# Three block products for the complex product across the edge in a graph convolution, with TensorE's sums dealt out between the pairs' weights

## The edit

TensorE makes seven blocks of 64 weights per column in place of six: across the edge there are three, combined from the two when the weights are set up. The features get a third part, the sum of the two across components, which TensorE sums directly from the turned inputs in six more matmuls of 112 columns. Per pair one multiplication of 384 elements replaces two of 256, and two sums (512 and 384 elements) replace one of 1024. At the group's end there are four products in place of three, and four matmuls; the fourth vector is the sum of the frame's two across vectors, held in `relv`. The sums for the next group are dealt out in three lots, after pairs 4, 5 and 6.

```diff
-        *prods, turned_out = rooms(bufB, 9 * T, *[(2, 8 * MM)] * 3, (3, U, MULT, 3))
+        *prods, turned_out = rooms(bufB, 9 * T, *[(2, R_ALL)] * 3, (4, U, MULT, 3))
...
-                    mm(ps[:, 2 * ((k // 2 + par) % 3) + k % 2, 0:R_DIM], hid[s][:, c * P:(c + 1) * P], w2c_sb[:],
+                    mm(ps[:, 2 * ((k // 2 + par) % 3) + k % 2, 0:R_ALL], hid[s][:, c * P:(c + 1) * P], w2c_sb[:],
                        start=True, stop=True).then_inc(r_ready, 1)
...
-            def sum_in(i):
-                pe.wait_ge(turned_in_ready, 3 * i + 3)
-                for k in range(3):
-                    ins = mm(turned_ps, id_sb[:], turned_in.rearrange("p (f i) -> p f i", i=3)[:, :, k],
-                             start=k == 0, stop=k == 2)
-                ins.then_inc(turned_in_summed, 1)
+            def sum_in(i, lots=range(3)):
+                for lot in lots:
+                    if lot == 0:
+                        pe.wait_ge(turned_in_ready, 3 * i + 3)
+                        for k in range(3):
+                            mm(turned_ps, id_sb[:], turned_in.rearrange("p (f i) -> p f i", i=3)[:, :, k],
+                               start=k == 0, stop=k == 2)
+                        continue
+                    across = turned_in.rearrange("p (c m v i) -> p c m v i", c=U, m=3, i=3)[:, :, lot]
+                    for k in range(3):
+                        ins = mm(across_ps, id_sb[:], across[:, :, :, k], start=lot == 1 and k == 0, stop=lot == 2 and k == 2)
+                    if lot == 2:
+                        ins.then_inc(turned_in_summed, 1)
 
             def sum_out(i):
-                pe.wait_ge(turned_out_ready, 3 * i + 3)
-                for m in range(3):
-                    ins = mm(out_ps, id_sb[:], turned_out[:, m * UV:(m + 1) * UV], start=m == 0, stop=m == 2)
+                pe.wait_ge(turned_out_ready, 4 * i + 4)
+                for m in range(4):
+                    ins = mm(out_ps, id_sb[:], turned_out[:, m * UV:(m + 1) * UV], start=m == 0, stop=m == 3)
                 ins.then_inc(turned_out_summed, 1)
 
             def conv_group(i, par):
-                weights(i, par, range(6, 10))
-                sum_in(i + 1)
-                weights(i, par, range(10, U))
+
+                for lot in range(3):
+                    weights(i, par, range(8 + 2 * lot - 2 * (lot == 0), 10 + 2 * lot))
+                    sum_in(i + 1, (lot,))
...
-                A(feats[par][:, :, 4 * MULT:FW], by_col[:, :, MULT:2 * MULT], ACT.Copy, scale=-1.0)
+                A(feats[par][:, :, 4 * MULT:FW], across_ps.rearrange("p (c f) -> p c f", c=U), ACT.Copy)
...
+                    sym, turn = w2_x[:, :, 2, :], w2_x[:, :, 1, :]
+                    link(V.tensor_tensor(w2_x[:, :, 0, :], turn, sym, ALU.subtract))
+                    link(V.scalar_tensor_tensor(out=turn, in0=turn, scalar=-1.0, in1=sym, op0=ALU.mult, op1=ALU.subtract))
...
+            link(V.tensor_tensor(relv[:], frame[:, :, 1], frame[:, :, 2], ALU.add))
...
-                    V.tensor_tensor(turned_5[:, :, m], xg[:, :, MULT:D].rearrange("p j (v i) -> p j v i", i=3),
+                    V.tensor_tensor(turned_5[:, :, -m % 3], xg[:, :, MULT:D].rearrange("p j (v i) -> p j v i", i=3),
...
-                    for o in range(2):
-                        multiplied[q] = note(V.tensor_tensor(
-                            prods[q % 3][:, :, (4 + 2 * o) * MM:(6 + 2 * o) * MM].rearrange("p c (u f) -> p c u f", u=MULT),
-                            rr[:, :, 4 * MM:R_DIM].rearrange("p c (u f) -> p c u f", u=MULT),
-                            f[:, :, (2 + o) * MULT:(4 + o) * MULT].unsqueeze(2).to_broadcast([P, 2, MULT, 2 * MULT]),
-                            ALU.mult))
+                    multiplied[q] = note(V.tensor_tensor(
+                        prods[q % 3][:, :, 4 * MM:R_ALL].rearrange("p c (u f) -> p c u f", u=MULT),
+                        rr[:, :, 4 * MM:R_ALL].rearrange("p c (u f) -> p c u f", u=MULT),
+                        f[:, :, 2 * MULT:FW].unsqueeze(2).to_broadcast([P, 2, MULT, 3 * MULT]), ALU.mult))
...
+                    note(V.tensor_reduce(
+                        sums[h][:, 2 * q:2 * q + 2, 0:2 * MULT],
+                        prods[q % 3][:, :, 0:4 * MM].rearrange("p c (k f) -> p c k f", f=2 * MULT), AX.X, ALU.add))
                     summed[q] = note(V.tensor_reduce(
-                        sums[h][:, 2 * q:2 * q + 2].rearrange("p c m u -> p c (m u)"),
-                        prods[q % 3].rearrange("p c (k f) -> p c k f", f=2 * MULT), AX.X, ALU.add))
+                        sums[h][:, 2 * q:2 * q + 2, 2 * MULT:5 * MULT],
+                        prods[q % 3][:, :, 4 * MM:R_ALL].rearrange("p c (k f) -> p c k f", f=MULT), AX.X, ALU.add))
...
-                for m in range(3):
-                    V.tensor_tensor(out_5[:, m], sums[h][:, :, 1 + m, :].unsqueeze(3).to_broadcast([P, U, MULT, 3]),
-                                    frame[:, bass.ds(group * U, U)][:, :, m, :].unsqueeze(2).to_broadcast([P, U, MULT, 3]),
-                                    ALU.mult).then_inc(turned_out_ready, 1)
+
+                fr = frame[:, bass.ds(group * U, U)]
+                by_u = sums[h][:, :, 2 * MULT:5 * MULT].rearrange("p c (u x) -> p c u x", x=3)
+                for m, (value, vector) in enumerate((
+                        (sums[h][:, :, MULT:2 * MULT], fr[:, :, 0, :]), (by_u[:, :, :, 0], fr[:, :, 1, :]),
+                        (by_u[:, :, :, 1], fr[:, :, 2, :]), (by_u[:, :, :, 2], relv[:, bass.ds(group * U, U), :]))):
+                    V.tensor_tensor(out_5[:, m], value.unsqueeze(3).to_broadcast([P, U, MULT, 3]),
+                                    vector.unsqueeze(2).to_broadcast([P, U, MULT, 3]), ALU.mult).then_inc(turned_out_ready, 1)
```

More of the change, by code:

```diff
@@ L300, in gnn_kernel @@
         w2_sb = sb("w2_sb", [HID + 1, R_DIM])
-        w2c_sb = sb("w2c_sb", [P, R_DIM])
+        w2c_sb = sb("w2c_sb", [P, 7 * MULT * MULT])
         b1_sb = sb("b1_sb", [HID, 1])
@@ L341, in gnn_kernel @@
         feats = [t.rearrange("p (c f) -> p c f", f=FW) for t in feats]
-        sums = [t.rearrange("p (c m u) -> p c m u", c=U, u=MULT)
-                for t in rooms(ring_rows[:].rearrange("p h r -> p (h r)"), 0, *[(U, 4, MULT)] * 2)]
-        *prods, turned_out = rooms(bufB, 9 * T, *[(2, 8 * MM)] * 3, (3, U, MULT, 3))
+        sums = [t.rearrange("p (c k) -> p c k", c=U)
+                for t in (*rooms(ring_rows[:].rearrange("p h r -> p (h r)"), 0, (U, 5, MULT)),
+                          *rooms(bufN, 4 * C7 * P + U * (2 * FW + 9 * MULT), (U, 5, MULT)))]
+        R_ALL = 7 * MM
+        *prods, turned_out = rooms(bufB, 9 * T, *[(2, R_ALL)] * 3, (4, U, MULT, 3))
         prods = [t.rearrange("p (c k) -> p c k", c=2) for t in prods]
         UV = U * 3 * MULT
-        turned_ps, out_ps = ps[:, 6, 0:UV], ps[:, 7, 0:UV]
+        turned_ps, across_ps, out_ps = ps[:, 6, 0:UV], ps[:, 6, UV:UV + U * MULT], ps[:, 7, 0:UV]
         DW = NB * D
@@ L1197, in conv_out @@
                 out_c = A_dj[:, :, bass.ds(i * U, U)]
-                A(out_c[:, 0:MULT, :].rearrange("p u c -> p c u"), sums[par][:, :, 0, :], ACT.Copy)
+                A(out_c[:, 0:MULT, :].rearrange("p u c -> p c u"), sums[par][:, :, 0:MULT], ACT.Copy)
                 A(out_c[:, MULT:D, :].rearrange("p w c -> p c w"), out_ps.rearrange("p (c w) -> p c w", c=U),
@@ L1442, in beside @@
                     w2_m = w2c_sb[0:HID + 1, 0:4 * MULT * MULT].rearrange("p (c u t v) -> p c u t v", c=2, u=MULT, t=2)
-                    w2_x = w2c_sb[0:HID + 1, 4 * MULT * MULT:R_DIM].rearrange("p (u t v) -> p u t v", u=MULT, t=2)
+                    w2_x = w2c_sb[0:HID + 1, 4 * MULT * MULT:R_ALL].rearrange("p (u x v) -> p u x v", u=MULT, x=3)
                     link(V.tensor_scalar(w2_m[:, 0, :, 0, :], w2_l[0], norm[0] * w000 * y0, None, ALU.mult))
@@ L1447, in beside @@
                     link(V.tensor_scalar(w2_x[:, :, 1, :], w2_k[:, :, :, 1], f_turn, None, ALU.mult))
-                    for dest, f in ((w2_m[:, 1, :, 1, :], f_along), (w2_x[:, :, 0, :], f_across)):
+                    for dest, f in ((w2_m[:, 1, :, 1, :], f_along), (w2_x[:, :, 2, :], f_across)):
                         link(V.tensor_scalar(dest, w2_k[:, :, :, 2], f, None, ALU.mult))
@@ L2137, in _ @@
             turned_5 = turned_in.rearrange("p (c m v i) -> p c m v i", c=U, m=3, i=3)
-            out_5 = turned_out.rearrange("p (m c u i) -> p m c u i", m=3, c=U, i=3)
+            out_5 = turned_out.rearrange("p (m c u i) -> p m c u i", m=4, c=U, i=3)
             dve.sem_inc(r_used, U // 2)
```

## The program it belongs to

```python
R = relu(abs_distances[:, None] @ w1 + b1) @ w2 + b2
Y = spherical_harmonics(rel_vec)
Fj = features[src]
for i, (mo, lo) in enumerate(RS):              # RS = [(8, 0), (8, 1)]
    acc = zeros((E, mo, 2 * lo + 1))
    for j, (mi, li) in enumerate(RS):
        Rb = R[:, r_off:r_off + sz].reshape(E, mo, mi, n_lf)
        Fb = Fj[:, ...].reshape(E, mi, 2 * li + 1)
        for k, lf in enumerate(range(abs(lo - li), lo + li + 1)):
            acc = acc + NORM[i] * einsum('euv,ef,evi,ofi->euo', Rb[..., k], Y_lf, Fb, W3J[lo, lf, li])
out = zeros(...).at[dst].add(msg)
```

## Baseline

| what | before |
|---|---|
| time, median of 3 | 2138.64 us |
| profiled execution: time, span | 2138.57 us, 2136.8 us |
| VectorE busy over the span | 1270.6 us (59%) |
| TensorE matmul busy over the span | 758.4 us (35%) |
| VectorE busy in 1250 to 1300 us | 48.44 of 50 us |
| TensorE matmul busy in 1250 to 1300 us | 36.85 of 50 us |
| granted clock in 1250 to 1300 us | 0.90 |
| L927 weight matmuls, 392 records | 142.6 us, mean 502 ns |

### Its profile

One profiled execution on the slowest core, in us unless ns is written; L12 is line 12 of the kernel. 1 busy time (PEld: TensorE's weight loads), 2 busy tenths in 40 slices (PEclk: granted clock), 3 DMA queues, 4 the chain that ended last, 5 costly groups with the idle time before them and its releaser, 6 DMA issues.

```text
span 2136.8 us, 11621 instructions
## 1 busy us (share of the span) xinstructions
PE 758.4 (35%) x2731; PEld 401.5 (19%) x2731; DVE 1270.6 (59%) x1771; ACT 386.3 (18%) x537; POOL 1295.7 (61%) x1262
## 2 busy tenths in 40 slices
PE   8817999910100450000006777740001990000000
PEld 2203555500100210000003333420001760000000
DVE  9926888779120319891996999999706801580000
ACT  0034565531000000210011111111100550010000
POOL 7855777777777778375027777300771077177776
PEclk9958999965555675555557999975555995555555
DMA  3094333341000020101011111101001100100000
GB/s 109 22 365 174 111 112 121 112 180 61 2 15 1 12 69 24 55 13 70 0 63 43 34 34 39 28 9 61 13 13 63 52 21 13 64 11 13 12 13 11
DMA packets 63256, 119.56 MB, mean 56 GB/s; under 512 B 26541, under 2 KB 46382, under 8 KB 60790
## 3 DMA queue, kind: packets, MB, share of 16 engines
q1 hardware_dynamic: 12118, 59.49, 7.1%
q10 hardware_dynamic: 11040, 41.06, 5.3%
q0 software_dynamic: 40064, 18.67, 5.2%
HBM read 61.47 MB, written 57.66 MB: 56 GB/s over the span
## 4 chain that ended last, share of the span: by engine, by line
POOL 54%; issue 18%; DVE 13%; PE 8%; DMA 5%; ACT 1%; SPq 0%; DVEq 0%; POOLq 0%; ACTq 0%; PEldq 0%
POOL bufG L659 9%; POOL out L746 9%; POOL bufG L737 9%; POOL bufG L667 6%; POOL landing L672 6%; POOL xd L648 6%; PE ps L761 4%; POOL cand_feeders L667 3%; DMA xs<-in_x 2%; POOL messages L672 1%; DVE bufB L1482 1%; PE ps L991 1%; POOL short_slots L672 1%; POOL bufB L667 1%; POOL e_t L667 1%
## 5 line engine op out<-in xcount | busy, mean ns | idle before, releaser
L667 POOL DMA_INDIRECT bufG<-edge_table,x_src_i x138 | 133.0, 963 | 298.6 <-DMA edge_table<-xd 155.9
L737 POOL DMA_INDIRECT bufG<-edge_table,src_slot_i x196 | 195.2, 996 | 167.3 <-DMA edge_table<-xd 106.3
L648 POOL DMA_INDIRECT xd<-in_x,dst_i x196 | 247.1, 1261 | 62.2 <-issue 59.4
L746 POOL DMA_INDIRECT out<-xd,node_i x196 | 196.3, 1001 | 103.5 <-issue 62.1
L659 POOL DMA_INDIRECT bufG<-node_records,src_i x196 | 199.4, 1017 | 96.0 <-issue 62.4
L672 POOL DMA_INDIRECT landing<-bufG,x_own_i x138 | 134.0, 971 | 42.1 <-issue 42.1
L927 PE MATMUL ps<-w2c_sb,bufN 128*128 128x384 f32 x392 | 142.6, 502 | 13.6 <-DVEq L2195 9.8
L1580 DVE TENSOR_TENSOR xs<-xs,bufG 128x1344 f32<-128x1344 f32 (+1 forms) x15 | 22.0, 1464 | 191.9 <-DMA bufG<-landing 190.6
L842 PE MATMUL ps<-bufB,link_f 128*128 128x32 f32 x10 | 3.2, 411 | 338.4 <-DVEq L1652 259.5
L2196 DVE TENSOR_REDUCE ring_rows<-bufB 128x64 f32<-128x1024 f32 x98 | 117.1, 1206 | 0.0
L1132 ACT ACTIVATE bufA<-xd 128x1344 f32<-128x1344 f32 (+1 forms) x15 | 18.7, 1248 | 468.7 <-DVE xd L1519 419.2
(11 more groups left out here) (461 smaller groups left out, 2246.0 us busy)
## 6 DMA issues: line engine op xcount, KB each, us to landing
bufB<-in_x ACTq DMA_DIRECT2D x27, 512.0 KB, 3.8
out<-bufB ACTq DMA_DIRECT2D x25, 512.0 KB, 2.7
edge_table<-xd SPq DMA_DIRECT2D x12, 672.0 KB, 3.0
bufG<-landing SPq DMA_DIRECT2D x12, 672.0 KB, 5.8
node_records<-bufA SPq DMA_DIRECT2D x4, 1700.0 KB, 9.4
node_records<-bufG SPq DMA_DIRECT2D x4, 1700.0 KB, 10.0
bufN<-in_wt_cols ACTq DMA_DIRECT2D x30, 224.0 KB, 3.5
bufG<-in_x SPq DMA_DIRECT2D x4, 1600.0 KB
```

What stands on the lines that cost most here:

```text
L648: pool.indirect_dma_start(xd[:, c, :], None, x[0:NR, :], bass.IndirectOffsetOnAxis(ap=dst_i[:, c:c + 1], axis=0)).then_inc(xd_landed if c ...
L667: pool.indirect_dma_start(dest(c), None, table, bass.IndirectOffsetOnAxis(ap=idx[:, c:c + 1], axis=0)).then_inc(landed, 16)
L737: pool.indirect_dma_start(bufG[:, c * D:(c + 1) * D], None, tables[2], bass.IndirectOffsetOnAxis(ap=src_slot_i[:, c:c + 1], axis=0)).then_inc(
L746: pool.indirect_dma_start(out, bass.IndirectOffsetOnAxis(ap=node_i[:, j:j + 1], axis=0), xd[:, j, :], None).then_inc(scattered, 16)
```

## Expected

VectorE sets the pace; its 18.6 us saving is eaten by waits growing 1.4 us per group, leaving the last group's 1.3 us against some 0.8 for the added vectors' set-up: 2137 us, range 2125 to 2147.

## Measured

Faster: a run takes 0.68% less time than it did.

The kernel after takes 2124.09 us (median of 4 runs, 2122.32 to 2125.21) against 2138.08 us before (4 runs, 2137.48 to 2139.21): ratio 0.9932, 95% interval 0.9919 to 0.9946.

The account below looks back on a forecast made before the run.

Parts of the forecast that it names:

- VectorE's terms: In each group, pairs shorten to about 2.15 us, saving 1.75; a fourth product adds 0.42; net 1.3, 18.6 in all.
- The step that failed: Sums for the next group: first lot still takes 3.67 us ahead of pair 5's weights; pair 5's wait grows 0.28 to 1.0.
- six short records of 112 columns: Second lot on TensorE: 0.22 us each or 1.3; pair 6 comes 2.8 us after pair 5, against 2.15 wanted, another 0.7.
- the rival with 0.35 a record: Short records weight-bound at 0.35 us each, both later lots longer, group grows 0.8 us: 2148 us; slower had chance 0.20.
- the growth of the waits: VectorE's waits for TensorE's weights at pairs 5 and 6 grow by 1.4 us per group, eating the 1.3 saved.
- the doubt: Whether TensorE keeps up: its next-group sums begin only after VectorE turns the inputs, so waits grow by 1.4 us per group.

## Afterwards

### Why the prediction was wrong

**The main cause.** VectorE sets the pace of the groups, and its work per pair fell from 2.39 to 2.12 us: one multiplication of 384 elements replaced two of 256, and two sums over 896 products replaced one over 1024. Seven pairs save 1.9 us, a fourth output product of 0.42 us takes some back, and the waits for TensorE grow from 0.28 to 0.50 us: 1.25 us by these terms. The group went from 20.53 to 19.36 us, 1.17 us less, and twelve groups from 247.76 to 233.73 us, the 14.0 us that the kernel gained. With TensorE's part of the change alone, VectorE as before, the kernel took 2137.95 us against 2137.24 for the kernel before beside it: TensorE's part alone gains nothing.

**VectorE's terms were right.** A pair was forecast at 2.15 us and took 2.12; the added product, 0.42 us, took the time from 1.26 us for three to 1.68 for four. The prediction put these terms at 18.6 us of gain if TensorE keeps up, and then took nearly all of it back for longer waits; 14.0 us were measured.

**The step that failed** was that the first lot of the sums for the next group (three matmuls, six records) "still takes 3.67 us", so that VectorE's waits for pairs 5 and 6 would grow by 1.4 us per group and eat the saving. It took 2.92 us, and the waits grew by 0.22 us per group, 2.9 us in all. The 3.67 us was not a fixed cost of these records, as the prediction took it, but their cost mostly at a granted clock of 0.50. Before, TensorE stood still 3.0 us ahead of each such lot in the steady groups and the clock fell behind that. After, it stood still 0.9 to 1.0 us, and the clock stayed at 1.00: TensorE's added work alone brought the idle time down to 1.56 to 1.80 us, and VectorE's shorter work, which comes to the turning sooner, did the rest. Two things show that it is the clock. With seven matmuls that nobody reads put into that wait of the kernel before, the same records took 2.92 us in 8 of 12 groups. And the kernel after has one group with 3.07 us of idle time, by a late gather: there the lot took 3.53 us and pair 5 came 1.12 us late, where I had forecast about 1.0.

The other traces fit. Of the twelve steady groups the clock fell in none where TensorE had stood still 0.90 to 1.01 us ahead of the lot (the kernel after), in 2 at 1.28 us (all lots in one place), in 4 at 1.45 us (the filled wait), in 3 at 1.56 to 1.80 us (TensorE's part alone) and in all twelve at 3.0 us (before).

The Trainium skill, on the page "TensorE: Matmul & The Clock Gate", section "HAM oscillation — how this bites in real kernels", describes this pattern: a wait that comes back in every turn of a loop throttles TensorE, so that each turn starts cold, and it is paid every time. The trace of before agrees: its lots took 3.45 to 3.73 us in all 14 groups, most of each at a clock of 0.50. In the example on that page of the Trainium skill the waits are for a DMA and longer than a turn's matmuls of about 2 us; here the wait was for VectorE, and behind waits of 1.28 to 1.80 us the clock already fell in some groups.

**A smaller miss** of the same sum: six short records of 112 columns were put at 1.3 us, 0.22 each, a figure for which the prediction gave no row. Pair 6's weights started 1253.72 - 1252.81 = 0.91 us behind the start of theirs, about 0.15 a record, so the rival with 0.35 a record, a slower kernel at 2148 us, falls too. Together the two terms are 0.75 + 0.39 = 1.1 us per group, which explains nearly all of the 1.2 us by which the growth of the waits was overrated. The prediction's own terms do not add up to its 2137 us either: 2138.64 - 18.6 + 13 x 1.4 + 0.8 is 2139.0 us. With the growth of the waits corrected by 13 x 1.2 = 15.6 us they give 2123.4, against 2124.09 measured.

**What was right in the doubt.** TensorE has no slack at that place. With 0.44 us of matmuls added to the first lot the wait rose by 0.45 us and the kernel to 2129.32 us. With all three lots in one place it took 2143.43 us, 0.31% slower than before, with a wait of 2.13 us for pair 5. So VectorE's saving arrives only because the added sums are dealt out between the pairs' weights: behind pair 5 they run under 2.12 us of VectorE's work all but for a wait of 0.21 us, and behind pair 6 no wait is left.

**What stays open.** The clock's share of the 14 us was not switched off by itself in every group of the kernel after; it is put together from the one cold group and from the run with a longer lot. I estimate it from the cold group: a wait of 1.12 us in place of 0.29 in twelve groups would take back 12 x 0.83, about 10 us. By that estimate the saving is VectorE's, but without the kept clock most of it would not have arrived. Filling the wait of the kernel before shortened twelve groups by 1.7 us, and TensorE's part alone by 2.5; neither showed in the medians, whose runs spread over 4 to 6 us.

### What to carry to other kernels

A duration in the trace is worth what the granted clock was when it was taken: before carrying a matmul's time over to a changed kernel, look at the clock in its own window and at the idle time ahead of it, which the change may shorten. Fuller work on an engine that waits can so make its records faster. And when work is added to an engine that feeds the pace-setter, ask behind which of its hand-overs the work can hide: in one place it cost 19 us more here than in three lots, where the waits grew by 2.9 us.

### What the hardware showed that I had not expected

Six records of 336 columns that read every third float32 took 2.92 us at clock 1.00 and 3.67 us mostly at 0.50, only a quarter more, where I would have looked for half the speed. In the timeline of the kernel after, eight records that read 336 columns in a row took 2.42 us at clock 1.00, and 4.57 us in the last group, where the clock was 0.50 from 1413 to 1417 us:

```profile
1241.56 2.42 PE L954 MATMUL ps<-bufB,id_sb 128*128 128x336 f32 x8
...
1413.04 4.57 PE L954 MATMUL ps<-bufB,id_sb 128*128 128x336 f32 x8 [7.46 <-DVE bufB L2224]
```

By the starts of the weight loads the strided records follow one another 0.44 us apart at clock 1.00 and 0.56 at 0.50; those in a row follow about 0.28 us apart at clock 1.00 (seven distances and a last record of 0.47 us) and 0.56 at 0.50. So the records in a row do run at half the speed at the lower clock. At full clock the reading of every third element costs some 0.16 us a record; at 0.50 it costs nothing that the distances show, and this is why the strided lot lost only a quarter.
